# Four products of a Hamilton real part: summed on TensorE in PSUM instead of on VectorE, with the engines' orders laid anew

## The chip, the cores and the metric

The kernel runs on the 8 cores of one Trainium2 chip. The batch of 16 sequences is split: each core takes two of them (512 tokens of 128 features each) and does the whole model for them, without talking to the others. The metric is device time in microseconds of the slowest core. The kernel before takes 617.01 us (median of 3 runs, 616.55 to 617.53).

## The reference, cut to what matters

There are two outer layers. Each is `x = x + s * g`, where `s` comes from an attention-like block and `g` from a gated mixture of experts. In the first outer layer the attention-like block is itself four small layers with quaternions:

```python
def _to_quaternion(x):
    return jnp.stack([x, jnp.diff(x, axis=1, prepend=x[:, :1]), jnp.roll(x, 1, axis=2), jnp.cos(x)], axis=-1)

q, k, v = jnp.split(qkv, 3, axis=-1)
qk = _hamilton(_to_quaternion(q), _to_quaternion(k))
qkv_p = _hamilton(qk, _to_quaternion(v))
f = jnp.fft.fftn(qkv_p.astype(jnp.complex64), axes=(-3, -2))
out = jnp.fft.ifftn(f * _spectral_filter(S), axes=(-3, -2)).real
a = out[..., 0] * (1.0 + 0.1 * _modulation(S))
return a.reshape(B, S, E) @ pw + pb
```

Only the real part (`out[..., 0]`) is used. The kernel multiplies k by v first, which gives four components w0 to w3, and then needs only the real part of q times w: four products of components, two with a plus and two with a minus (the sign of one is already in how a difference of q is formed). The transforms over heads and head features, the filter and the way back become a multiplication by a constant 128x128 matrix (the Hartley matrix), then by a table, then by a second matrix that is folded into the projection's weights.

The second outer layer is local attention with 16 heads over windows of 128 tokens, and a mixture of 32 experts.

## The kernel before

**Streams.** The work of a core is cut into streams of steps. Streams a and b are the two halves (256 tokens each) of the first sequence in the four quaternion layers, c and d the two halves of the second. Stream u is all expert units of both outer layers (66 units: gate, up and down products and the gating on VectorE). Stream t is the attention of the second outer layer, first for sequence 0, then for sequence 1. Small streams do routing (p, r), weight loads (l) and the setup (s).

**What sets the order.** Each engine has a string in the table `ORDER`, one letter for each step; `take_turns` issues the next step of the stream that the letter names. An engine runs its instructions in exactly this order, and waits on semaphores for the others. Nothing is decided at run time.

**The step that is changed.** In a quaternion layer VectorE runs the steps "ham0" to "ham14" for a half. "ham0" to "ham12" (13 instructions) form w0 to w3 in the buffer `acc` as one tile of 4 x 256 columns; "ham13" multiplies it by the four components of q (128x1024); "ham14" has two instructions: components 0 and 1 minus components 2 and 3 (128x512, into `tmp`), and the sum of the two halves of that (128x256, into `z`, the first quarter of `acc`). Then TensorE multiplies `z` by `hart_w` ("hart", one product of 128x256), VectorE multiplies the result by a table into `zc` ("hart" of VectorE), TensorE projects it ("proj") and VectorE adds it to the stream ("proj"). For the first sequence these buffers are parts of one large buffer, `arena`, so its rows read `arena<-arena`; for the second they read `acc`, `tmp` and `comps`. The bank that holds the result is bT for the first sequence and bA for the second.

Every VectorE step of a half waits for the one before it on the semaphore `ham`; TensorE's "hart" waits until `HAM_OPS` instructions of the layer have signalled.

**The seam.** When a and b have done their four layers, the "join" (two multiplications and two additions on VectorE, L1018 and L1021) forms the input of the second outer layer for sequence 0. Stream t begins there. Streams c and d then still have most of their fourth layer to do.

SyncE issues the loads and the "rolls" (DMAs that shift q, k and v by one feature, L515 and L516). Late loads wait on half a's `ham` semaphore.

Of the kernel before, what the change touches and what calls it, by code (L numbers as in the profile page):

```python
# [15 lines left out]
P = 128  # L16
# [36 lines left out]
HAMS = 15  # L53
# [102 lines left out]
def has_work(engine, stream, step):  # L156
# [6 lines left out]
    if engine == "act":  # L163
# [7 lines left out]
    "pe": "abababababcddcbdsaddccabcuubauuuuuuubauuauubauuduabuubuuuuuubcaubuaududcuabcuuudcuucuudcdcduuuuuccuddubb"  # L171
           "dcuuauaububuauauababuuauabubcadbcdcudcuudccdduuucucbbcuuaaudbdbubauabadauubucuuabacbuuauuuuccuuucucububa"
           "baaubuuabuadbdabadudcdudtututttcuududuttduucututututuutttutttutttuuttuuutttutttdtdudtttuctuctdutduucuttt"
           "ututttdtcutudtuctutttuttuttttuuuutuuututcuutttuutuuttttuuttcutuuutututuuttutuuuuututtuttuuuututuuututttu"
           "tttutututuuuttuuutttuttttuttttuututuuututttuttttuututttuuutttututttttuttuutuuutttututtttuutuuuuttuuuuttt"
           "uttttuttuutututuutttutttuttuutututuutttuttttuttuutttuuutttutttutuuuttuutttututt",
    "act": "abbaababaabababapbabbccbdadddpdcbddsadcccdcuccbcudcauabuaaaabbubbudabubadbcubbaauabbadbacadcuccddccddubc"
           "cuacddudcddccdddcbdcubaaaabbbaabcuaabbabaaubbababbacdcdbuccdccddducccacuccduccbdcbbbadabbadaaadudbdbdaab"
           "babuaabbaubaacbacduccccubuabababbaabbaaddcddcdduttttduddtccdudtdutcddttttuttctccttttutttdctttttutttttttt"
           "tuttduttdtdtuttttttcttutddttctddctttttttutttttctcttuttuttttttutttccuttttttttutttttutttututtttuttuttttttt"  # L180
           "ttuttttuttttuttttttttuttutttutttttttttttuttttutttttttttttutttttttutttttttutttttutttuttttttttutttttuttttt"
           "tttttuttttttuttttttttuttttttttttttutttttutttttttutttttu",
    "dve": "abaabpbabsacbdaabpbabacdbdacbabpabpapbabababababababpdbapcubabuadccucupcucddcdcudcdcudcdcdacducabdbududc"
           "dudcdcdubdcdacucbubbaabaubababauababcacbadubabdbaubabababudbacbdaduadadcccdcucdcdcdcdcdcdcdauabcbucdcdcd"
           "cdcadubcdcdbbbabababababababababuacbcbaudababadbabuacbacaccacuccccccccucbcbcdaacudddcdudcdbucabbubaadbab"
           "ababababauabababubababadbabaubadbadauddddddcudcddbabattuddurrrurtdurtrutttudttddctducdtcddcdtdccuttdcttd"
           "cudttudtdctdcdtccdccdctccdtuctuttuttcuututctttutuutttttuttduuttuuuttututtuutuuutttudttuttucutucutuututtu"
           "utuuurtutuuttuttutrutrrtuututtutuutttuurtrttttuttuuttuttuutttuututttttuuttuttttutututttuutuuttutututuutt"
           "tuuutttuttuuttttuuuttutttuuttttutuutttuttuutttttututtututtuuttututttt",
    "pool": "abababacddcbcdbcadababdccbaddcbacdabbbacdacdccbadbabcabdabadctdttttdtcdcttttdtcttttttttttttttttttttttttt"  # L190
           "tttttttttttttt",
    "sp": "llbaalblllllcddcbaabldlclclldablablccddbabattdttdcctttttttttttttttttttttttttttttt",
# [25 lines left out]
HAM_OPS = 16  # L218
# [3 lines left out]
def program(nc, x, first, rows, attn_w, fc_w, hart, aproj_w, mproj_w, consts, consts_b, c_sel0, w_gate, w_up, w_down,  # L222
# [4 lines left out]
    with ctx:  # L227
# [128 lines left out]
        hart_w = sb("hart_w", [P, D])  # L356
# [115 lines left out]
        def _(sp):  # L472
# [12 lines left out]
            load(hart_w[:, :], hart, loaded["hart"])  # L485
# [271 lines left out]
        def _(dve):  # L757
# [113 lines left out]
            def quaternions(no, h, l, k):  # L871
# [53 lines left out]
                if k == 14:  # L925
                    tt(15, e, w[:, 0:2, :], w[:, 2:4, :], ALU.subtract)
                    tt(16, z[no][:, m], e[:, 0, :], e[:, 1, :], ALU.add)
# [169 lines left out]
        def _(pe):  # L1097
# [26 lines left out]
            def s_part(name, n):  # L1124
                if name == "hart_w":

                    pe.wait_ge(loaded["hart"], 2 * 16)
                    for l in range(L):
                        ins = mm(bC[:, l * D:(l + 1) * D], hart_w[:, :], st_pw[:, l, :], start=True, stop=True)
# [288 lines left out]
```

## Time and profile before

| | |
|---|---|
| median of 3 runs | 617.01 us (616.55 to 617.53) |
| profiled execution | 617.31 us; span of its slowest core 615.1 us |
| spans of the cores | 611.8 to 615.1 us, mean granted clock 0.93 to 0.95 |
| TensorE matmul busy | 500.4 us (81%), 2292 instructions |
| VectorE busy | 461.9 us (75%), 1237 instructions |
| ScalarE busy | 369.0 us (60%) |
| GpSimd busy | 195.4 us (32%) |
| chain that ended last | PE 42%, DVE 36%, ACT 8%, POOL 6% of the span |

Times are microseconds from the start of the span, and the rows are those of the slowest core. PE is TensorE, PEld its weight loads, DVE VectorE, ACT ScalarE, POOL GpSimd, SP SyncE. A product of 4-byte numbers shows as two MATMUL records in the trace, so a count of x2 at one place is one product of the program. The granted clock of TensorE is given as a share of 2.4 GHz; 0.50 is the lower of its two levels, 1.2 GHz, and a value in between is a mean over a stretch that had both.

The share of busy time over the whole span hides that the stages have different limits: up to the seam, while the four quaternion layers run, VectorE is the fuller engine; later it is TensorE.

### The profile page before, as it was taken

The numbers are of one execution on the slowest core, as the hardware profiler recorded it, in microseconds if no ns is written. First come the engines' busy times: TensorE is split into PE (matmuls) and PEld (weight loads), VectorE is DVE, ScalarE is ACT, GpSimd is POOL, SyncE is SP. The second block draws the span as 40 slices with busy tenths as digits, with TensorE's granted clock in tenths as the row PEclk, the third lists the DMA queues.
The fourth block names the chain that finished last, engine by engine and source line by source line (L and its number), as shares of the span: only waits on it lengthen the run. The fifth ranks groups of instructions, "written<-read, shape, count | busy, mean of one in ns | idle before, by whom it ended". The sixth has DMA issues, their size and how long they took to land.

```text
span 615.1 us, 7753 instructions; the slowest of 8 cores (611.8 to 615.1 us)
## 1 busy us (share of the span) xinstructions
PE 500.4 (81%) x2292; PEld 288.4 (47%) x2292; DVE 461.9 (75%) x1237; ACT 369.0 (60%) x860; POOL 195.4 (32%) x259
## 2 busy tenths in 40 slices
PE   2327798977767895789877999999999998989986
PEld 1215364644535462357443556554445454444543
DVE  2589999899998979975999954666886546665453
ACT  3725567555765676156767587773756566556464
POOL 4251414144262545023453133331320333332220
PEclk9755999888969797879989999999999999999999
DMA  8352102318030011000311100110111101111100
GB/s 204 95 185 96 51 0 52 102 28 279 6 107 3 23 27 53 0 1 1 80 40 36 35 18 18 35 36 0 35 36 34 31 21 36 36 34 36 35 1 18
DMA packets 18026, 30.19 MB, mean 49 GB/s; under 512 B 3200, under 2 KB 11776, under 8 KB 16832
## 3 DMA queue, kind: packets, MB, share of 16 engines
q1 hardware_dynamic: 17984, 29.69, 17.4%
q8 instruction: 19, 0.31, 0.2%
q14 instruction: 23, 0.19, 0.1%
HBM read 14.47 MB, written 0.52 MB: 24 GB/s over the span
## 4 chain that ended last, share of the span: by engine, by line
PE 42%; DVE 36%; ACT 8%; POOL 6%; issue 5%; SPq 1%; DMA 1%; DVEq 0%; POOLq 0%; ACTq 0%
DVE arena L884 8%; PE bT L1102 5%; DVE acc L884 4%; PE bC L1306 4%; PE bT L1249 4%; PE bU L1297 4%; PE bG L1286 4%; DVE tmp L884 3%; PE bT L1232 3%; DVE unit L1091 3%; PE bT L1201 3%; POOL rsA L557 2%; DVE arena L1036 2%; ACT arena L619 2%; DVE arena L1043 2%
## 5 line engine op out<-in xcount | busy, mean ns | idle before, releaser
L600 POOL TENSOR_TENSOR arena<-arena,tables 128x512 f32<-128x512 f32 x32 | 43.8, 1370 | 164.8 <-DMA arena<-arena 161.0
L884 DVE TENSOR_TENSOR arena<-arena 128x512 f32<-128x512 f32 (+2 forms) x128 | 89.8, 753 | 1.3 <-POOL arena L588 1.0
L619 ACT ACTIVATE arena<-bT 128x512 f32<-128x512 f32 (+2 forms) x112 | 53.1, 502 | 41.6 <-PE bT L1102 35.3
L1286 PE MATMUL bG<-xn_f,w_g 128*128 128x512 f32 x132 | 72.1, 629 | 6.2 <-DVE unit L1085 4.1
L1306 PE MATMUL bC<-unit,w_d 128*128 128x512 f32 x132 | 74.1, 645 | 1.4 <-DVE unit L1091 1.3
L717 ACT ACTIVATE arena<-arena,nmax 128x256 f32<-128x256 f32 (+1 forms) x128 | 59.9, 470 | 11.3 <-DVE nmax L1043 11.1
L1102 PE MATMUL bT<-first,arena 128*128 128x128 f32 x332 | 54.2, 288 | 11.3 <-ACT arena L636 8.3
L555 POOL TENSOR_TENSOR veA<-mvA,epsT 128x2 f32<-128x2 f32 x36 | 14.2, 395 | 151.8 <-DVE mvA L775 151.8
L1043 DVE CUSTOM_DVE_ANT_0 arena<-bT,consts_b 128x256 f32<-128x256 f32 (+1 forms) x128 | 42.9, 386 | 23.4 <-PE bT L1201 23.3
L1102 PEld LDWEIGHTS bT<-first,arena 128*128 128x128 f32 x332 | 38.4, 145 | 37.7 <-issue 19.7
L1091 DVE TENSOR_TENSOR unit<-bU,unit 128x512 f32<-128x512 f32 x66 | 45.3, 686 | 8.6 <-PE bU L1297 4.9
L610 POOL TENSOR_TENSOR arena<-arena 128x512 f32<-128x512 f32 x32 | 44.7, 1415 | 5.8 <-POOL arena L600 3.0
L1297 PE MATMUL bU<-unit,w_u 128*128 128x512 f32 x64 | 35.7, 641 | 7.2 <-DVE unit L1083 7.2
L1249 PE MATMUL bT<-arena 128*64 128x128 f32 (+1 forms) x320 | 31.4, 323 | 12.3 <-ACT arena L619 11.1
L1249 PEld LDWEIGHTS bT<-arena 128*64 128x64 f32 x320 | 20.9, 136 | 37.5 <-issue 21.1
L1055 DVE TENSOR_TENSOR arena<-bT,arena 128x256 f32<-128x256 f32 x32 | 13.5, 422 | 30.9 <-ACT arena L619 30.9
L1297 PE MATMUL bU<-xn_f,w_u 128*128 128x512 f32 x68 | 35.6, 605 | 0.0
L884 DVE TENSOR_TENSOR tmp<-comps 128x512 f32<-128x512 f32 x48 | 34.8, 739 | 0.3
L1201 PE MATMUL bT<-arena 64*128 64x256 f32 (+1 forms) x256 | 33.0, 375 | 1.8 <-DVE nmax L1043 1.4
L557 POOL TENSOR_TENSOR rsA<-veA,nhalf 128x2 f32<-128x2 f32 x36 | 33.3, 924 | 2.8
L884 DVE TENSOR_TENSOR acc<-acc,tmp 128x512 f32<-128x512 f32 x48 | 33.9, 724 | 0.2
L707 ACT ACTIVATE arena<-bT 128x512 f32<-128x512 f32 x32 | 19.1, 598 | 23.4 <-PE bT L1232 22.0
(198 smaller groups left out, 1059.6 us busy)
## 6 DMA issues: line engine op xcount, KB each, us to landing
arena<-arena SPq DMA_DIRECT2D x128, 64.0 KB, 2.0
arena<-arena SPq DMA_DIRECT2D x8, 240.0 KB
comps<-comps SPq DMA_DIRECT2D x8, 240.0 KB
w_a<-in_w_qkv SPq DMA_DIRECT2D x1, 1536.0 KB, 8.0
w_g<-in_gate_w SPq DMA_DIRECT2D x1, 1088.0 KB, 8.3
w_u<-in_up_w SPq DMA_DIRECT2D x1, 1088.0 KB, 9.3
w_d<-in_down_w SPq DMA_DIRECT2D x1, 1088.0 KB, 11.4
w_fc<-in_fc_w SPq DMA_DIRECT2D x1, 1024.0 KB, 9.8
```

The lines of the kernel that those rows point to most:

```text
L557: ins = nc.gpsimd.tensor_tensor(rs, ve, nhalf[:, 0:k], ALU.pow)
L619: return nc.scalar.activation(dst, src, ACT.Copy)
L717: ins = nc.scalar.activation(live, live, ACT.Exp, bias=nmax[:, h, w:w + 1], scale=-1.0, accum_out=rsum[:, w, h:h + 1])
L884: V_.tensor_tensor(dst, i0, i1, op).then_inc(ham[no][h], 1)
L1043: ins = V_.tensor_tensor_reduce(probs[:, h, w, f:], b[:, k * 2 * WIN + f:(k + 1) * 2 * WIN], maskb[:, f:], -1.0, -MASKED, ALU.add, ALU.min ...
L1091: V_.tensor_tensor(hu, bU[:, :], s_h, ALU.mult).then_inc(h_ready, 1)
L1102: return nc.tensor.transpose(dst, src, ident[0:k, 0:k])
L1201: ins = mm(t_bank(s)[:, ((k + 1) * 2 - n) * WIN:(k + 1) * 2 * WIN], Q[f, w * WIN:(w + 1) * WIN], Kk[f, (w + 1 - n) * WIN:(w + 1) * WIN], s ...
L1249: mm(b[h * DH:(h + 1) * DH, to * WIN:(to + wide) * WIN], V[:, key, h, :], probsT[:, h, at * WIN:(at + wide) * WIN], start=i == 0, stop=i = ...
L1286: mm(bG[:, :], g, xn_f[n][:, :], start=True, stop=True).then_inc(g_full, 1)
L1297: mm(bU[:, :], up, xn_f[n][:, :] if layer else xw, start=True, stop=True).then_inc(u_full, 1)
L1306: ins = mm(bC[:, :], down, hu, start=first, stop=last)
```

## The change

The two instructions of "ham14" go; HAMS and HAM_OPS are 14. The Hartley matrix is loaded together with its negative (`hart_w` is now 128 x 2 x 128). TensorE's "hart" multiplies the four components of `acc`, the first two with the matrix and the last two with the negative, and adds all four products in the same bank. The order strings of all five engines are new.

```diff
@@ -50,7 +50,7 @@
 SEG_ENDS = [n - 1 for n in SEG_STARTS[1:]] + [len(UNITS) - 1]
 LAYER0_UNITS = NB * UNITS0
 TB = 3
-HAMS = 15
+HAMS = 14
 R0_CHUNKS, R1_CHUNKS = 4, 6
 
 LOADS, PAUSES = 15, 64
@@ -215,7 +215,7 @@
 ROPE_AT = {t: n for n, t in enumerate(ROPE_ORDER)}
 
 ANGLES = {"kv": (slice(1, 3), 0), "q": (slice(0, 1), 1)}
-HAM_OPS = 16
+HAM_OPS = 14
 R0_STEPS, R0_TOP, R1_STEPS = 14, 1, 27
 
 
@@ -353,7 +353,7 @@
 
         st_rows = unit[:, 0:2, :].rearrange("p n (l d) -> p n l d", l=L)
         st_pw = tmp[1][:, 1, :].rearrange("p (l n) -> p l n", l=L)
-        hart_w = sb("hart_w", [P, D])
+        hart_w = sb("hart_w", [P, 2, D])
 
 
         loaded = {n: sem("loaded_" + n) for n in ("first", "rows", "attn", "fc", "hart", "mproj", "consts", "experts0",
@@ -482,7 +482,7 @@
             load(first_sb[:, :], first, loaded["first"])
             load(w_att[:, :, :, :], attn_w, loaded["attn"])
             load(w_fc[:, :, :], fc_w, loaded["fc"])
-            load(hart_w[:, :], hart, loaded["hart"])
+            load(hart_w[:, :, :], hart, loaded["hart"])
             load(st_pw, aproj_w, loaded["hart"])
             load(st_rows, rows.unsqueeze(0).to_broadcast([P, 2, L, D]), loaded["rows"])
 
@@ -922,9 +922,6 @@
                     dve.wait_ge(diffed[no][h], angle_no(l, "q") + 1 + h)
                     dve.wait_ge(rolled_q[no][h], 32 * (l + 1))
                     tt(14, w, a, w, ALU.mult)
-                if k == 14:
-                    tt(15, e, w[:, 0:2, :], w[:, 2:4, :], ALU.subtract)
-                    tt(16, z[no][:, m], e[:, 0, :], e[:, 1, :], ALU.add)
 
             def r_part(name, n, k):
 
@@ -1126,7 +1123,7 @@
 
                     pe.wait_ge(loaded["hart"], 2 * 16)
                     for l in range(L):
-                        ins = mm(bC[:, l * D:(l + 1) * D], hart_w[:, :], st_pw[:, l, :], start=True, stop=True)
+                        ins = mm(bC[:, l * D:(l + 1) * D], hart_w[:, 0, :], st_pw[:, l, :], start=True, stop=True)
                     ins.then_inc(hp_mm, 1)
 
             def a_part(n, h, name, l):
@@ -1171,7 +1168,8 @@
                         ins = mm(whole[:, i * HT:(i + 1) * HT], w_att[:, l, "qkv".index(which), :], xf[ws][:, m],
                                  start=True, stop=True)
                 if name == "hart":
-                    ins = mm(bank, hart_w[:, :], z[ws][:, m], start=True, stop=True)
+                    for k in range(4):
+                        ins = mm(bank, hart_w[:, k // 2, :], acc[ws][:, k, m], start=k == 0, stop=k == 3)
                 if name == "proj":
                     ins = projection(bank, tile_nos, [zc[ws]], [w_hp[:, l, :]], rows_b[:, 0, l, :])
                 if name == "gate_T":
@@ -1371,7 +1369,7 @@
         "rows": np.stack([i["L0_attn_aproj_b"], i["L0_attn_mproj_b"]]),
         "attn_w": i["L0_attn_attn_w"].reshape(L, D, H, 3, HD).transpose(1, 0, 3, 2, 4).reshape(D, L, 3, D),
         "fc_w": i["L0_attn_fc_w"].transpose(1, 0, 2),
-        "hart": hartley(),
+        "hart": np.stack([hartley(), -hartley()], 1),
         "aproj_w": i["L0_attn_aproj_w"].transpose(1, 0, 2),
         "mproj_w": i["L0_attn_mproj_w"].reshape(L, FC, P, D).transpose(2, 0, 1, 3),
     }, {
```

Each of the five strings of `ORDER` is replaced; one line of one of them, before and now:

```diff
-    "sp": "llbaalblllllcddcbaabldlclclldablablccddbabattdttdcctttttttttttttttttttttttttttttt",
+    "sp": "lablllllllabddccbaballcddcballabclcdlbadlbattcdtctdtttttttttttttttttttttttttttttt",
```

Three places of the new orders. The first is VectorE in layer 3 of the first sequence, from the "ham13" of b (the first row of 128x4x256) to the "hart" of a (the row that reads bT0). Before:

```order
L884 TENSOR_TENSOR arena<-arena 128x4x256
L884 TENSOR_TENSOR arena<-arena 128x2x256
L884 TENSOR_TENSOR acc<-acc,tmp 128x2x256
L884 TENSOR_TENSOR arena<-arena 128x2x256
L884 TENSOR_TENSOR arena<-arena 128x256
L884 TENSOR_TENSOR arena<-arena 128x4x256
L1009 TENSOR_TENSOR arena<-bT1,consts 128x256
L884 TENSOR_TENSOR arena<-arena 128x2x256
L884 TENSOR_TENSOR arena<-arena 128x256
L1091 TENSOR_TENSOR unit<-bU,unit 128x512
L1012 TENSOR_TENSOR xr0<-bT1,xr0 128x256
L1009 TENSOR_TENSOR arena<-bT0,consts 128x256
```

The same place now:

```order
L884 TENSOR_TENSOR arena<-arena 128x4x256
L884 TENSOR_TENSOR arena<-arena 128x2x256
L884 TENSOR_TENSOR arena<-arena 128x4x256
L884 TENSOR_TENSOR tmp<-comps 128x2x256
L1006 TENSOR_TENSOR arena<-bT1,consts 128x256
L884 TENSOR_TENSOR acc<-acc,tmp 128x2x256
L1088 TENSOR_TENSOR unit<-bU,unit 128x512
L884 TENSOR_TENSOR tmp<-comps 128x2x256
L1006 TENSOR_TENSOR arena<-bT0,consts 128x256
L1009 TENSOR_TENSOR xr0<-bT1,xr0 128x256
```

The pairs 128x2x256 and 128x256 of "ham14" are gone. Between b's "ham13" and its "hart" stand a row of a, a's "ham13" and a row of half d; between a's "ham13" and its "hart" one more row of d, b's "hart", another row of d, an expert's row and a third row of d. The first projection (xr0) now comes after both "hart" steps.

The second place is TensorE at the same point: b's Hartley step writes bT1, a's bT0. Before:

```order
L1297 MATMUL bU<-unit,w_u0 128x512
L1174 MATMUL bT1<-arena,hart_w 128x256
L1286 MATMUL bG<-xn_f1,w_g0 128x512
L1116 MATMUL bT1<-rows_b,share 128x256
L1120 MATMUL bT1<-w_hp,arena 128x128 x2
L1174 MATMUL bT0<-arena,hart_w 128x256
L1102 MATMUL bT1<-first,gate_f0 128x128 x2
L1116 MATMUL bT0<-rows_b,share 128x256
L1120 MATMUL bT0<-w_hp,arena 128x128 x2
```

Now:

```order
L1295 MATMUL bU<-unit,w_u0 128x512
L1172 MATMUL bT1<-arena,hart_w 128x256 x4
L1172 MATMUL bT0<-arena,hart_w 128x256 x4
L1113 MATMUL bT1<-rows_b,share 128x256
L1117 MATMUL bT1<-w_hp,arena 128x128 x2
L1113 MATMUL bT0<-rows_b,share 128x256
L1117 MATMUL bT0<-w_hp,arena 128x128 x2
L1284 MATMUL bG<-xn_f1,w_g0 128x512
L1291 MATMUL bU<-gates1,sel0 128x512
```

Eight products stand one behind another, and the gate product of the experts that stood between the two halves now follows both projections.

The third place is SyncE at the start of the kernel, behind the loads that wait for nothing. `arena<-arena` with 2x256 columns is the roll of a half's keys and values, with 256 columns that of its queries. Before:

```order
L474 DMA consts<-in_consts 128x544
L515 DMA arena<-arena 120x2x256
L516 DMA arena<-arena 8x2x256
L515 DMA arena<-arena 120x2x256
L516 DMA arena<-arena 8x2x256
L515 DMA arena<-arena 120x256
L516 DMA arena<-arena 8x256
L474 DMA consts_b<-in_consts_b 128x384
L515 DMA arena<-arena 120x256
L516 DMA arena<-arena 8x256
L474 DMA w_mp<-in_mproj_w 128x2048
```

Now:

```order
L515 DMA arena<-arena 120x2x256
L516 DMA arena<-arena 8x2x256
L474 DMA consts<-in_consts 128x544
L474 DMA consts_b<-in_consts_b 128x384
L474 DMA w_mp<-in_mproj_w 128x2048
L474 DMA sel0<-in_c_sel0 96x1024
L474 DMA w_g0<-in_w_gate 128x2048
L474 DMA w_u0<-in_w_up 128x2048
L474 DMA w_d0<-in_w_down 128x2048
L515 DMA arena<-arena 120x256
L516 DMA arena<-arena 8x256
L515 DMA arena<-arena 120x256
```

The rolls of the queries have moved behind the five loads, of which the last waits for the ninth product of half a.

## Rows read from the trace of the kernel before

**Rows 1.** Windows, all engines: stretch, its length, busy time of each (count), clock, DMA

```profile
core 4: us, PE busy (x) PEld busy (x) DVE busy (x) ACT busy (x) POOL busy (x), PEclk, DMA share, GB/s
40.00:282.00 242.00, 187.54 (x736) 114.33 (x737) 221.70 (x496) 138.54 (x280) 83.03 (x133) 0.87 0.18 55
282.00:360.00 78.00, 66.79 (x328) 38.78 (x326) 72.14 (x207) 56.18 (x132) 26.32 (x27) 0.98 0.15 38
...
360.00:616.00 256.00, 233.58 (x1192) 126.62 (x1190) 148.97 (x469) 154.50 (x410) 71.62 (x57) 0.99 0.11 28
```

**Rows 2.** Line L1021, the join's additions: durations in ns, first and last start

```profile
L1021 DVE TENSOR_TENSOR x<-arena,x x2: 425/427/429, 281.2 to 282.0; 128x256 f32<-128x256 f32 x2
```

**Rows 3.** Waits of VectorE, 40 to 282 us: total us, times, longest

```profile
DVE xr L1012 <- PE bT L1120: 6.2, 7, 1.5
DVE unit L1091 <- PE bU L1297: 3.7, 2, 1.9
DVE acc L1009 <- PE bA L1174: 2.8, 1, 2.8
...
DVE arena L1009 <- PE bT L1174: 1.0, 1, 1.0
```

**Rows 4.** Timeline of VectorE, layer 0 of d and c: start, duration, instruction

```profile
95.91 1.21 DVE L884 TENSOR_TENSOR acc<-comps,acc 128x1024 f32<-128x1024 f32 x1
97.05 0.68 DVE L884 TENSOR_TENSOR tmp<-acc 128x512 f32<-128x512 f32 x1
97.76 0.43 DVE L884 TENSOR_TENSOR acc<-tmp 128x256 f32<-128x256 f32 x1
98.10 0.69 DVE L884 TENSOR_TENSOR tmp<-acc 128x512 f32<-128x512 f32 x1
98.82 0.42 DVE L884 TENSOR_TENSOR acc<-tmp 128x256 f32<-128x256 f32 x1
99.28 0.42 DVE L1009 TENSOR_TENSOR acc<-bA,consts 128x256 f32<-128x256 f32 x1
```

**Rows 5.** Tile hart_w, matmuls: durations, first and last start

```profile
L1174 PE MATMUL bT<-arena,hart_w x16: 379/483/634, 58.7 to 260.9; 128*128 128x256 f32 x16
...
L1174 PE MATMUL bA<-acc,hart_w x16: 379/379/483, 98.6 to 349.9; 128*128 128x256 f32 x16
```

**Rows 6.** Windows of line L1174 alone: PE busy, PEld busy, clock, DMA

```profile
280.00:300.00 20.00, 0.00 (x0) 0.00 (x0) 1.00 0.11 27
...
340.00:360.00 20.00, 1.29 (x4) 0.68 (x4) 1.00 0.11 27
```

**Rows 7.** Timeline of TensorE, at the half clock, then at the full

```profile
268.12 1.91 PE L1297 MATMUL bU<-unit,w_u 128*128 128x512 f32 x2
269.82 0.64 PE L1102 MATMUL bT<-first,arena 128*128 128x128 f32 x2
...
272.82 1.03 PE L1181 MATMUL bT<-arena,w_fc 128*128 128x256 f32 x4
273.69 0.59 PE L1174 MATMUL bA<-acc,hart_w 128*128 128x256 f32 x2
```

**Rows 8.** Timeline of VectorE at the start

```profile
22.77 1.09 DVE L860 CAST rows_b<-unit 128x1024 bf16<-128x1024 f32 x1
...
27.86 1.23 DVE L884 TENSOR_TENSOR arena<-arena 128x1024 f32<-128x1024 f32 x1
```

**Rows 9.** Timeline of SyncE, then DMA issues with their median time to landing

```profile
49.46 0.33 SPq L474 DMA_DIRECT2D w_d<-in_w_down  x1
59.77 0.95 SPq L515 DMA_DIRECT2D comps<-comps  x1
...
arena<-arena SPq DMA_DIRECT2D x128, 64.0 KB, 2.0
...
w_d<-in_w_down SPq DMA_DIRECT2D x1, 1024.0 KB, 4.8
```

**Rows 10.** Waits of TensorE, 40 to 300 us

```profile
PE bA L1102 <- ACT tmp L636: 10.6, 5, 4.6
PE bT L1105 <- issue: 8.5, 1, 8.5
```

More of the change, by code:

```diff
@@ L177 @@
[L177 to L182, printed above, removed]
@@ L190 @@
-    "pool": "abababacddcbcdbcadababdccbaddcbacdabbbacdacdccbadbabcabdabadctdttttdtcdcttttdtcttttttttttttttttttttttttt"
+    "pe": "aabbabababscdcddcdcabdabuuabcuuuubuuubuauauuuabuuabucuuuduuauububaubduadcuucuuuduucdcuuucducduuuucdcdubd"
+           "cbaauuubuuauabuababuuuauubabcdcbdauuucuddccdcuducucbuucbdauabdbubauabaduaucbubauuabcuuauuuuuuccuccuubaba"
+           "uububaubauadbadbadududuutdcttuttucdutducuudututtuuttuuutttutttttututuututttuttdttdudtttuutductuuutdcutct"
+           "tdttttutcuutdtutuutttcttutttuutuututuuutcuutttututtuuttutucttuuuutttuuuututtuuuuututtuttuuuutuuuuttutttu"
+           "tttutututuuuttuuutttuttttuttttuutuuuttuutttuttttuututuuttuutttuttttttutututuuututtutttttuutuuuuttuuuuttt"
+           "utttttutuututtuuutttuttttutuututuututttuttttttuuuttutuutttutttutuuuttuutttututt",
@@ new lines @@
+    "act": "ababababaaabbabaabbbdccdabpdcdcddacpcbsdcdudubbdcauccauaabbaabbuuadbduabbbbacuaacbbaaubddacucccddccdduuc"
+           "bcddcaddcdccdccdudbbuaaaabbaabbdcuababaaabbubbbaubcacdaddccdccdduucbcccacducccdbcbbbdababdadaaaudbdbdaba"
+           "bbaabubbauaaaucabcccccuubdbbaaabbaabbaauddddcddttctutddtcudcdccdutddtdttttutttctdttttuttctttttuttttttttt"
+           "utcduttdtduttttttddttttutdtcdcttttttutttcttttttctcutttutttttttttuctttutcttttutttttutttuutttttuttuttttttt"
+           "ttuttttuttttuttttttttutttuttuttttttttttuttttuttttttttttttutttttttutttttutttttttutttuttttttttutttttuttttt"
+           "tttttttutttuttttttttttttutttttttttuttttttutttttttuttttu",
@@ new lines @@
+    "dve": "abaabbabpaaacbbadbpbsabababaccabddbabpababapababpbpapbudbabuapcududddudccdcudcddcudcdadabubccucucdcdcudc"
+           "cbcduadbcduccbbubabaauababubabababcucddabaubababaaabudbcbacaacccucdddcdudcudcdcdcadabcbcdcuddcdcddacubdc"
+           "cddbbbubaabababababababacbcabubadabadaubcabbcaccaauccccccccucbccbcaaducddddudbdccubbbaubauaababababababa"
+           "baubabababaadbdudabbaaducdddddudddbcbaatutuddrrrurtudurtctttuddtttrudtudddtcddttddttcuttddtucdtdcdctccdc"
+           "ccdctcdcutcuctuttuttctuuccttututtutttttutuututtuuttututtutuuuttuttutduttuutudctuuutucttuutuuurtutuuttutt"
+           "urturtrututututtuutttuurtrttttuttuuttuttuuttutuuttuttttututttttutututtuututtuttuututuutttuututtuttuutttt"
+           "ututututtuuttttuuttutttutuutttttuttututtutuuttututttt",
@@ L191 @@
+    "pool": "ababaabdcbcdcdbadabcbbaadccdcdcdbaabbacdbcadcbadcbababcabdadctdtttdtctdttcttdttctttttttttttttttttttttttt"
            "tttttttttttttt",
-    "sp": "llbaalblllllcddcbaabldlclclldablablccddbabattdttdcctttttttttttttttttttttttttttttt",
+    "sp": "lablllllllabddccbaballcddcballabclcdlbadlbattcdtctdtttttttttttttttttttttttttttttt",
 }
```

13 lines of the change are left out of this document (removed).

## The prediction

> **What bounds the kernel now.** I read the windows first, because the two engines that matter change places. From 40 us to 282 us VectorE is busy for 221.70 of 242 us (92%), TensorE for 187.54 (77%) at a mean granted clock of 0.87; from 360 us to the end TensorE is busy for 233.58 of 256 us and VectorE for 148.97 [rows 1]. So the first layer is VectorE's and the rest TensorE's. The seam is the join of the first batch element: the add that makes its input of the second layer starts at 281.2 and 282.0 us [rows 2], and every step of stream t hangs on it. What VectorE saves before the seam pulls all behind it forward, as long as nothing else becomes late. Then the waits of VectorE in the first stretch: the largest are 6.2 us for the projection, 3.7 us for an expert product and, for the Hartley result itself, one wait of 2.8 us and one of 1.0 us [rows 3]. They are few: VectorE is short of time there, not of input.
>
> **What is removed.** Per half (a, b, c, d) and layer two VectorE instructions go, "ham14": a subtraction of 128x512 and an addition of 128x256. Two such pairs stand in a row from 97.05 to 99.28 us, 2.23 us, so 1.11 us a pair [rows 4]. There are 16 (4 halves, 4 layers). The first batch element's Hartley products run from 58.7 to 260.9 us, all eight halves before the seam; of the second's, 98.6 to 349.9 us [rows 5], none run from 280 to 300 us and two (four records, two for each product) from 340 to 360 us [rows 6], so six lie before. Before the seam VectorE gets 14 x 1.11 = 15.5 us back, after it 2 x 1.11 = 2.2 us.
>
> **What is added.** Each Hartley step has four products instead of one: 48 more of 128x256. At the full clock two of them take 272.82 to 273.69 us, 0.435 us each; at the half clock a product of 128x512 takes 268.12 to 269.82 us, 1.70 us, so 0.85 us for 256 columns [rows 7]. Three more cost 1.30 us at 2.4 GHz and 2.55 us at 1.2 GHz. A mean of 0.87 is the half clock in 26% of the time, which gives 1.63 us, and 14 x 1.63 = 22.8 us before the seam. TensorE has 242 - 187.54 = 54.5 us without a matmul there. After the change 54.5 - 22.8 - 15.5 = 16 us would be left of a stretch of 226 us, if all of VectorE's gain came through. It fits, but TensorE would then be as full as VectorE, and both work through fixed orders.
>
> **The cover of the longer product.** The result is due 1.11 us sooner on VectorE and takes 1.30 to 2.55 us longer on TensorE, so the instructions that stand on VectorE between "ham13" and "hart" decide. In layer 3 of the first element the new order puts 128x512, 128x1024, 128x512 there for b, and 128x512, 128x256, three of 128x512 for a. By 0.69, 1.21 and 0.42 us [rows 4] that is 2.6 and 3.2 us. Four products take 1.74 us at the full clock, and a's, which begin 1.9 us after b's, are done 1.7 us after a's "ham13": no wait. At the half clock b's take 3.4 us (0.8 us late), and a's stand behind them and end at 6.8 us, against VectorE's arrival at 1.9 + 3.2 + 0.8 = 5.9 us: 0.9 us late. A boundary of two halves thus loses 0 or 1.7 us. I take 1.0 us, the smaller wait that before shows on this result [rows 3], for it also stands for the expert products that now queue behind eight products in a row. Seven boundaries (four of a with b, three of c with d) cost 7 us; the bounds are 0 and 12 us.
>
> **After the seam.** Two pairs less give at most 2.2 us (from 282 to 360 us VectorE is busy for 72.14 of 78 us); six products more cost 6 x 0.435 = 2.6 us where TensorE is the bound [rows 1]. I take their difference, 0.4 us of loss, with -2.2 and +2.6 us as ends.
>
> **What the new orders move.** Three moves could cost something; I put them at nothing. First, the copies that split the bias rows stood ahead of the first "ham" step, from 22.77 to 27.86 us [rows 8]; they now stand behind the third. Their time stays, and the first step waits for the roll of its keys instead. 2 us either way. Second, SyncE now issues the rolls of the first queries behind five loads, the last of which waits for the ninth product of half a. Before, it went out at 49.46 us, and the next issue, of the second element's roll, only at 59.77 us [rows 9]. The rolls of a and b take four issues; behind the load's landing of 4.8 us, or in the 2.0 us of a small swap [rows 9], a's lands 4 to 7 us after that ninth product. In the new order VectorE has nine instructions of 0.69 us and two groups of the router in between, over 6 us. It is hidden, by little: 0 to 1 us. Third, the Hartley load is 64 KB larger; the bias rows, which are loaded behind it, were used at 22.77 us [rows 8], and nothing on the chain is later by more than 0.4 us, which the copies' new place hides.
>
> **Sum.** -15.5 + 7 + 0.4 = -8.1 us on the profiled execution of 617.31 us (span 615.1 us and 2.2 us around it), 609.2 us; that execution lies 0.3 us above the median of 617.01 us, so the forecast is 608.9 us. Its own range is 604 to 613 us: covers between 3 and 11 us.
>
> **Rivals.**
> All comes through. Every quad is covered, TensorE's half-clock stretches grow fewer because it has more to do, and the seam moves by all of 15.5 us. For it: the waits on the Hartley result are 3.8 us in all [rows 3], and TensorE has 54.5 us free. Against it: 16 us of room in 226 us. Time: 617.0 - 15.5 - 1 = 600.5 us, range 598 to 604. The Trainium skill, "Trace Analysis", section "Identifying the Most-Contended Engine", says that the busy share of matmuls is no good measure of TensorE's headroom, and that the share of weight loads is one of two better ones; it would be read here as room enough. What the trace shows of that is 114.33 us of weight loads in 242 us, 47%, against 77% for the matmuls [rows 1]; I do not follow it further, because with products of four bytes the matmuls follow each other at 0.435 us without a gap [rows 7], so here the matmul column is the time that is taken.
>
> The cover is lost. If the two halves stand at the half clock at most boundaries, and the projections behind them come later too, a boundary costs 2.2 us and not 1.0 us: 15.4 us in seven, all of the gain. For it: the largest single wait on this result was 2.8 us [rows 3], and the half clock is granted just where TensorE waits for VectorE's run of products. Against it: the orders put work between. Time 617 us, range 613 to 618.2.
>
> TensorE becomes the bound of the first layer too; this one is slower. Its place is the stretch from 40 us to the seam, its price the 22.8 us of added products. It decides once more than 54.5 - 22.8 = 31.7 us of TensorE's idle time cannot be filled, since the rest is then too little for the new work. For it: much of that time is not VectorE's to shorten: 10.6 us in five waits for ScalarE's normalised rows and 8.5 us in one wait at a bf16 transpose [rows 10]. Against it: the waits for VectorE's products shrink with the removed pairs. If 36 us cannot be filled, the stretch grows by 4.3 us, with 0.4 us behind the seam 622 us.
>
> That the change does not do what it says I leave out: each half loses its two instructions and gains three products in the order of both engines.
>
> **How the numbers follow.** Forecast 0.48, all comes through 0.16, cover lost 0.22, TensorE bound 0.14. About 0.2% (1.2 us) is what a measurement of this kernel can tell from no change: below 615.8 us is faster, up to 618.2 us the same. Of the lost cover I put 0.12 below 615.8 us and 0.10 within. So faster 0.76, same 0.10, slower 0.14. The range goes from 601 us, which leaves out half of the second case, to 618.5 us, which leaves out the last.
>
> **What would show it.** In the profile after, the adds of the join should start near 273 us (before 281.2 us), 264 to 267 us if all comes through. VectorE's busy time falls by 16 to 18 us and TensorE's rises by 15 to 25 us; the stretch from 40 us to the join should show TensorE above 85% busy. The waits of "hart" on VectorE should sum to 5 to 9 us. The forecast is wrong if the join comes no earlier than 279 us, if the time behind the join changes by more than 4 us either way, or if the rolls of the queries hold VectorE at "ham13" of layer 0 for more than 1 us.

## The result, and the profile after

The changed kernel takes 601.43 us (median of 4 runs, 600.43 to 603.82); the kernel before took 617.27 us in the same session. The ratio is 0.973, 95% interval 0.967 to 0.979. In a later session it was 0.970 (0.961 to 0.979). The gain of 15.8 us is twice the 8.1 us that I forecast, and the time is that of the rival "all comes through" (600.5 us). Where fewer runs of a kernel are given below than were made, the others fell into a state in which the cores of a die run at a lower clock, and they are left out.

The join first, as in [rows 2]. This is the changed kernel's line of the join's additions on its slowest core (durations in ns, first and last start; L1018 is L1021 of before):

```profile
L1018 DVE TENSOR_TENSOR x<-arena,x x2: 425/425/425, 260.7 to 262.2; 128x256 f32<-128x256 f32 x2
```

On the slowest core it starts 20.5 us sooner than before, but these are two different cores, and the join spreads over 4 us from core to core. The median over the eight cores is 278.05 us before and 260.35 us after. So I work the account out for one core, core 0. Its join in the kernel before, then in the changed one:

```profile
L1021 DVE TENSOR_TENSOR x<-arena,x x2: 426/426/426, 278.3 to 279.1; 128x256 f32<-128x256 f32 x2
```

```profile
L1018 DVE TENSOR_TENSOR x<-arena,x x2: 424/424/424, 260.0 to 261.4; 128x256 f32<-128x256 f32 x2
```

And core 0's windows up to its join, before and after (stretch, length, busy time of PE, PEld, DVE, ACT, POOL with counts, granted clock, DMA share, GB/s):

```profile
0.00:40.00 40.00, 12.31 (x40) 8.57 (x40) 18.99 (x68) 19.78 (x39) 14.36 (x42) 0.78 0.56 165
40.00:278.00 238.00, 183.69 (x732) 112.00 (x732) 220.93 (x493) 137.11 (x278) 83.81 (x133) 0.88 0.19 57
```

```profile
0.00:40.00 40.00, 12.97 (x48) 9.71 (x48) 22.07 (x73) 18.50 (x38) 16.39 (x43) 0.81 0.62 167
40.00:260.00 220.00, 187.22 (x802) 122.23 (x803) 202.30 (x460) 135.60 (x276) 79.88 (x129) 0.94 0.20 62
```

The third number is VectorE's. Up to the join it works 18.99 + 220.93 = 239.9 us before and 22.07 + 202.30 = 224.4 us after: 15.5 us less, the 14 pairs. It is idle for 21.0 us before 40 us and for 17.1 us from there to 278 us in the kernel before; after, for 17.9 us and 17.7 us. The start gained 3.1 us, and the idle time behind 40 us, where I had set aside 7 us for the longer products, rose by 0.6 us: -15.5 - 3.1 + 0.6 = -18.0 us between the two window ends, 278 and 260 us. With each core counted to its own join, the medians of the eight cores are close to this: 15.2 us less work, 2.6 us less idle time up to 40 us and 0.5 us more behind it. In the later profile of the changed kernel the last is 2.0 us less. TensorE works only 3.5 us longer, with 70 matmul records more (42 products are 84; eight records of other products now come before 40 us, and six behind the join), and its clock is 0.94 instead of 0.88.

Behind the join core 0 needs 335.4 us (595.4 - 260.0) and needed 335.6 us (613.9 - 278.3). The medians of the eight cores are 335.2 us before, 337.2 us after and 335.8 us in the later profile, so most cores lose a little there. The slowest core gained less than core 0, as the spans show (core, span, mean granted clock):

```profile
core 0: 595.4 us, clock 0.962
...
core 4: 600.1 us, clock 0.951
...
core 7: 601.7 us, clock 0.953
```

Six cores end within 2 us of one another; cores 4 and 7 reach the join with the rest (261.4 and 260.7 us), need 338.7 and 341.0 us behind it, and have the lowest mean clocks (the others 0.961 to 0.965). So the span of the slowest core fell by only 13.4 us in this execution, which is the slowest of its four (603.82 us); the median of the four fell by 15.8 us. Why those two cores were granted less I can't say.

The waits of VectorE from 40 to 262 us, on the slowest core (total us, times, longest), answer to [rows 3]:

```profile
DVE acc L1006 <- PE bA L1172: 3.5, 3, 3.0
DVE xr L1009 <- PE bA L1117: 3.4, 4, 1.9
DVE arena L1006 <- PE bT L1172: 3.0, 2, 1.8
DVE xr L1009 <- PE bT L1117: 1.8, 3, 0.7
```

L1006 is the Hartley result: 6.5 us in five waits, 3.8 us before. The projection (L1009) waits 5.2 us, less than the 6.2 us for its bT bank alone before; the expert product, 3.7 us before, is no longer among the large ones. VectorE waits in other places, not for longer.

### The profile page after: what moved, and what is told of

The parts are those of the page before. It is cut to its first block, busy times and chain, and to the rows that moved or that the text cites. A ratio compares the mean times of both kernels' runs of the same rounds, so it can differ in the third digit from the quotient of the medians.

```text
span 601.7 us, 7910 instructions; the slowest of 8 cores (595.4 to 601.7 us)
## 1 busy us (share of the span) xinstructions
PE 510.9 (85%) x2388; PEld 304.9 (51%) x2388; DVE 448.9 (75%) x1205; ACT 365.4 (61%) x857; POOL 196.4 (33%) x259
## 3 DMA queue, kind: packets, MB, share of 16 engines
q1 hardware_dynamic: 17984, 29.75, 17.7%
## 4 chain that ended last, share of the span: by engine, by line
PE 48%; DVE 31%; POOL 6%; ACT 6%; issue 5%; SPq 2%; DMA 2%; DVEq 0%; POOLq 0%
DVE arena L884 6%; PE bT L1099 5%; PE bG L1284 5%; PE bT L1247 5%; PE bU L1295 4%; PE bT L1230 4%; PE bC L1304 4%; PE bT L1199 3%; DVE arena L1033 3%; DVE acc L884 3%; DVE unit L1088 3%; DVE tmp L884 3%; POOL rsA L557 2%; PE bT L1234 2%; DVE arena L1040 2%
## 5 line engine op out<-in xcount | busy, mean ns | idle before, releaser
L884 DVE TENSOR_TENSOR arena<-arena 128x512 f32<-128x512 f32 (+1 forms) x112 | 80.3, 769 | 2.2 <-ACT arena L680 1.4
L1284 PE MATMUL bG<-xn_f,w_g 128*128 128x512 f32 x132 | 70.6, 617 | 8.1 <-DVE unit L1082 6.4
L1304 PE MATMUL bC<-unit,w_d 128*128 128x512 f32 x132 | 68.9, 603 | 5.2 <-DVE unit L1088 5.2
L717 ACT ACTIVATE arena<-arena,nmax 128x256 f32<-128x256 f32 (+1 forms) x128 | 60.0, 471 | 11.4 <-DVE nmax L1040 11.3
L1040 DVE CUSTOM_DVE_ANT_0 arena<-bT,consts_b 128x256 f32<-128x256 f32 (+1 forms) x128 | 43.1, 386 | 18.0 <-PE bT L1199 17.8
L1052 DVE TENSOR_TENSOR arena<-bT,arena 128x256 f32<-128x256 f32 x32 | 13.5, 422 | 44.5 <-ACT arena L619 44.5
L1247 PE MATMUL bT<-arena 128*64 128x128 f32 (+1 forms) x320 | 33.5, 340 | 7.7 <-ACT arena L619 6.5
L742 ACT ACTIVATE unit<-bG 128x512 f32<-128x512 f32 x32 | 19.0, 593 | 24.8 <-PE bG L1284 20.1
L1295 PE MATMUL bU<-unit,w_u 128*128 128x512 f32 x64 | 33.1, 598 | 1.1 <-DVE unit L1080 1.1
L1075 DVE SCALAR_TENSOR_TENSOR unit<-unit,bG 128x512 f32<-128x512 f32 x34 | 23.1, 679 | 14.5 <-ACT unit L745 14.5
L745 ACT ACTIVATE unit<-bG 128x512 f32<-128x512 f32 x34 | 20.2, 595 | 22.3 <-PE bG L1284 20.5
```

The costliest lines, as they stand in the source:

```text
L717: ins = nc.scalar.activation(live, live, ACT.Exp, bias=nmax[:, h, w:w + 1], scale=-1.0, accum_out=rsum[:, w, h:h + 1])
L884: V_.tensor_tensor(dst, i0, i1, op).then_inc(ham[no][h], 1)
L1040: ins = V_.tensor_tensor_reduce(probs[:, h, w, f:], b[:, k * 2 * WIN + f:(k + 1) * 2 * WIN], maskb[:, f:], -1.0, -MASKED, ALU.add, ALU.min ...
L1247: mm(b[h * DH:(h + 1) * DH, to * WIN:(to + wide) * WIN], V[:, key, h, :], probsT[:, h, at * WIN:(at + wide) * WIN], start=i == 0, stop=i = ...
L1284: mm(bG[:, :], g, xn_f[n][:, :], start=True, stop=True).then_inc(g_full, 1)
L1295: mm(bU[:, :], up, xn_f[n][:, :] if layer else xw, start=True, stop=True).then_inc(u_full, 1)
```

## The experiments

Two theories stood at the start. By "room", TensorE has space for the products and the order matters little; by "orders", the new strings are what makes the products cheap. Each ratio is to the kernel before, run on the same chip; joins are medians over the eight cores.

| arithmetic | orders | ratio (95%) | join, us |
|---|---|---|---|
| before | before | 1 | 278.1 |
| four products | before | 1.017 (1.013 to 1.022) | 284.2 |
| before | new | 1.003 (1.001 to 1.005); 0.993 (0.989 to 0.997) | 279.4; 276.0 |
| four products | new | 0.973 (0.967 to 0.979) | 260.4 |

**The new arithmetic in the old orders.** All five strings are those of before, with the letters of "ham14" struck out of VectorE's; the rest is the changed kernel. One of the strings:

```diff
-    "sp": "lablllllllabddccbaballcddcballabclcdlbadlbattcdtctdtttttttttttttttttttttttttttttt",
+    "sp": "llbaalblllllcddcbaabldlclclldablablccddbabattdttdcctttttttttttttttttttttttttttttt",
```

> The changed arithmetic (four products on TensorE, no ham14) in the orders of the kernel before, with only the ham14 steps struck from VectorE's string. Theory 'room' (the removed pairs come through whole because TensorE had idle time and a higher clock once it has more to do; the orders matter little): 600 to 604 us, join near 261 us. Theory 'orders' (a quad needs work between ham13 and hart on VectorE, which the old orders do not have, so about half is lost there, and the new orders give it back): 607 to 613 us, join near 268 us, waits of VectorE on the Hartley result 8 us or more before the join.

Measured: 630.2 us (628.5 to 631.0), ratio 1.017 (1.013 to 1.022). It is slower than before, which neither theory had. Its waits of VectorE from 40 to 285 us, and its window:

```profile
DVE acc L1006 <- PE bA L1172: 13.0, 6, 4.1
DVE arena L1006 <- PE bT L1172: 12.7, 7, 4.9
```

```profile
40.00:285.00 245.00, 197.89 (x818) 127.50 (x819) 205.14 (x467) 138.47 (x280) 81.80 (x133) 0.90 0.18 55
```

VectorE's work has gone (205.14 us), but thirteen waits stand before the 14 results, 25.7 us in all. Neither engine is full: TensorE works 81% of the stretch. The longest wait is at the end of layer 0, here on TensorE (start, duration, instruction) and on VectorE (with the wait and its releaser in brackets):

```profile
58.22 5.35 PE L1172 MATMUL bT<-arena,hart_w 128*128 128x256 f32 x16
```

```profile
58.07 0.69 DVE L868 SCALAR_TENSOR_TENSOR comps<-comps 128x512 f32<-128x512 int32 x1
63.69 0.76 DVE L1006 TENSOR_TENSOR arena<-bT,consts 128x256 f32<-128x256 f32 x2 [4.93 <-PE bT L1172]
```

The eight products of both halves take 5.2 us (the next matmul starts at 63.41), 0.65 us each, at a granted clock of 0.66. VectorE is at its last instruction when they begin, and then stands still. The same place in the changed kernel:

```profile
53.14 3.62 PE L1172 MATMUL bT<-arena,hart_w 128*128 128x256 f32 x16
56.59 1.02 PE L1284 MATMUL bG<-xn_f,w_g 128*128 128x512 f32 x2
```

```profile
53.50 1.21 DVE L884 TENSOR_TENSOR arena<-arena 128x1024 f32<-128x1024 f32 x1
...
55.68 1.01 DVE L836 TENSOR_TENSOR r_hit<-consts,r_idf 128x64 f32<-128x64 f32 x1
56.61 0.41 DVE L1006 TENSOR_TENSOR arena<-bT,consts 128x256 f32<-128x256 f32 x1
```

Here the eight products take 3.45 us, at the full clock (granted 1.00), and the router's small instructions stand on VectorE while they run. The result comes without a wait.

**Products alone, in the old orders.** The kernel before, with its Hartley product issued four times in its place, each time with the same operands:

```diff
                 if name == "hart":
-                    ins = mm(bank, hart_w[:, :], z[ws][:, m], start=True, stop=True)
+                    for k in range(4):
+                        ins = mm(bank, hart_w[:, :], z[ws][:, m], start=True, stop=True)
```

> The kernel before with its Hartley product simply done four times over in the same place (each overwrites the last): the cost of TensorE's added work alone, nothing taken from VectorE. Theory 'room': TensorE's idle time before the join (54.5 us) takes it, and its mean clock up to the join rises from 0.87 to 0.90 or more; 617 to 621 us. Theory 'orders': each boundary waits 1 to 2 us longer for the result, with seven boundaries before the join, 624 to 632 us.

Measured: 631.9 us, ratio 1.021 (1.016 to 1.026), join 287.8 us, 9.7 us later than before. Its waits on the result:

```profile
DVE acc L1009 <- PE bA L1175: 7.7, 6, 2.9
DVE arena L1009 <- PE bT L1175: 6.7, 6, 1.7
```

That is 14.4 us. The kernel above differs from this one by the 14 removed pairs; its join is 3.6 us sooner, and its waits on the result are 11.3 us longer. Of 15.5 us of removed work, 11.3 us turned into waiting. The Trainium skill, "Perfetto Trace Analysis", section "Identifying the Most-Contended Engine", says to take the engine with the highest occupancy and optimize it first. VectorE is that engine up to the join (92% [rows 1]), and in the old orders relieving it gave back less than a quarter of what was taken off.

**The new orders with the old arithmetic.** HAMS, HAM_OPS, "ham14" and the single product are back; the strings are the new ones, with "ham14" of VectorE put in behind "ham13":

```diff
-HAMS = 14
+HAMS = 15
...
-HAM_OPS = 14
+HAM_OPS = 16
```

> The old arithmetic (ham14 on VectorE, one product) in the new orders, each ham14 put right behind its ham13. Theory 'room': the new orders alone are worth nothing, 616 to 620 us. Theory 'orders': they carry 6 to 8 us of the gain by themselves, 608 to 612 us.

Measured: 620.8 us, ratio 1.003 (1.001 to 1.005). Now TensorE waits for VectorE (its waits from 40 to 280 us; L1174 is the Hartley product, L1116 the projection):

```profile
PE bT L1174 <- DVE arena L884: 12.3, 5, 3.9
PE bT L1116 <- DVE arena L1009: 7.1, 4, 4.3
PE bA L1174 <- DVE acc L884: 5.3, 3, 3.9
```

In the kernel before the same three are 10.0 us in all, not 24.7 us:

```profile
PE bT L1116 <- DVE arena L1009: 4.9, 5, 1.3
PE bT L1174 <- DVE arena L884: 3.8, 4, 1.6
...
PE bA L1174 <- DVE acc L884: 1.3, 1, 1.3
```

One may object that "ham14" right behind "ham13" pairs two dependent steps, so I ran it also one step later:

> The old arithmetic in the new orders once more, with each ham14 one step behind its ham13 and not right behind it (the first try, 621.0 us, made the three instructions follow each other). If the new orders help the old arithmetic at all, it shows here: under 614 us. If they are only right together with the removed pairs: 617 to 622 us.

Measured: 617.7 us (615.7 to 618.7), ratio 0.993 (0.989 to 0.997), join 276.0 us. So the new orders alone are worth between -2 and 4 us; they are made for an arithmetic without "ham14".

**One product in the new orders.** The changed kernel with only the first of the four products; the other three components are left out of the sum.

```diff
-                    for k in range(4):
-                        ins = mm(bank, hart_w[:, k // 2, :], acc[ws][:, k, m], start=k == 0, stop=k == 3)
+                    ins = mm(bank, hart_w[:, 0, :], acc[ws][:, 0, m], start=True, stop=True)
```

> The changed kernel with only the first of the four products (the other three components are left out). Its VectorE work and orders are those of the changed kernel, so the difference to 601.4 us is the price of the three added products there. Theory 'room': their price is only what lies behind the join, 0 to 3 us: 598 to 602 us, and the mean clock up to the join falls back below 0.92. Theory 'orders' (the cover is what the price hangs on): with perfect covers the same, with my forecast's 1 us a boundary 7 us less: 592 to 595 us.

Measured: 597.5 us (597.0 to 599.2), ratio 0.965 (0.960 to 0.969), join 259.8 us. Against the later of the two kernels above, only "ham14" is missing: 0.993 - 0.965 is 0.0286 of 617 us, 17.6 us, with some 4 us either way by the two intervals, and 16 pairs of 1.11 us are 17.8 us. (Against the earlier one it is 23.6 us.) The joins differ by 16.2 us, for 14 pairs of 15.5 us. So in the new orders the removed work comes through whole. Against the changed kernel three products are missing in each step: 0.965 to 0.973 or 0.970 in its two sessions, 3 to 5 us, with the joins about 1 us apart at most. The price lies behind the join, where the median core needs 333.1 us here and 337.2 or 335.8 us there. Its window up to the join on its slowest core, core 3 (from core to core TensorE's work up to the join is 173.8 to 180.3 us, with medians of 176.5 us and a clock of 0.91):

```profile
40.00:260.00 220.00, 180.57 (x720) 110.34 (x720) 203.85 (x463) 135.30 (x276) 78.12 (x130) 0.89 0.20 62
```

**The cover taken away.** The changed kernel, but on VectorE each half's "hart" follows its own "ham13" at once; the other steps keep their order. One piece of the string, around the end of layer 0:

```diff
-    "dve": "abaabbabpaaacbbadbpbsabababaccabddbabpababapababpbpapbudbabuap...
+    "dve": "abaabbabpaaacbbadbpbsabababaccabddbabpababapabaabpbbppudbabuap...
```

> The changed kernel, its orders kept but for one thing: on VectorE each hart step stands right behind its own ham13, so nothing covers the four products (in the changed kernel 2 to 6 instructions do). Theory 'cover' (the four products cost only what VectorE's order doesn't cover; the first four runs showed 25.7 us of waits on the Hartley result in the old orders against 6.5 us in the new): each of the 14 quads before the join is now waited for, 1.74 us at the full clock, so waits on the result of 25 to 35 us and 620 to 630 us. Theory 'fit' (all engines' orders only fit together, the place of this one step matters little): 602 to 608 us.

Measured: 647.7 and 649.2 us (the kernel before 617.9 to 621.3 us beside it), join 301.9 us. Its waits on the result:

```profile
DVE arena L1006 <- PE bT L1172: 23.2, 8, 4.8
DVE acc L1006 <- PE bA L1172: 16.7, 6, 4.1
```

39.9 us in 14 waits, 2.9 us each; the join moved by 41.5 us. The cover theory had the direction and about half of the size. Without what stands between "ham13" and "hart", this arithmetic loses more at the join than the new orders bring it over the old ones (24 us).

**Can the cover be put into the old orders?** The first experiment again, with "hart" and the projection of VectorE moved up to three steps later in 14 of 16 places. By the cover theory this should bring most of the gain; by "fit", waits only change their place.

> The changed arithmetic in the orders of before (the kernel that took 630.2 us), with VectorE's steps hart and proj each moved up to three steps later (14 of 16; the last layer of c and d stays). Theory 'cover': the 25.7 us of waits fall to about 10 us and the time to 614 to 620 us, though not to 601, as the other engines' orders still expect VectorE 17 us busier. Theory 'fit': 626 to 632 us, the waits only move to the projection.

Measured: 628.8 us, ratio 1.013 (1.008 to 1.019), join 287.9 us. The waits on the result fell from 25.7 to 1.7 us, and these are the largest now (40 to 290 us):

```profile
DVE xr L1009 <- PE bT L1117: 10.6, 11, 1.5
DVE unit L1088 <- PE bU L1295: 4.6, 5, 1.9
DVE acc L884 <- ACT comps L680: 4.5, 2, 2.5
DVE arena L868 <- ACT arena L670: 4.4, 3, 2.6
DVE xr L1009 <- PE bA L1117: 3.9, 5, 1.0
```

Every step behind the moved one is late: the projection, the experts, then the next layer's inputs from ScalarE. Fit had the time and the place of the waits. Cover alone is not enough: by the strings, 82 steps of VectorE stand between "ham13" and "hart" in the 14 places before the join, against 45 in the first experiment and 52 in the changed kernel, and yet the join came no sooner. The other strings were laid for the old times of this one; that no other change of this string alone would help is not shown. A small change in the new orders did little as well: in the changed kernel I moved b's "hart" one or two steps later in layers 1 and 3 of the first sequence.

```diff
-            "cbcduadbcduccbbubabaauababubabababcucddabaubababaaabudbcbacaacccucdddcdudcudcdcdcadabcbcdcuddcdcddacubdc"
+            "cbcduadbcduccbbubabaauababubabababcucddabaubababaaaubdbcbacaacccucdddcdudcudcdcdcadabcbcdcuddcdcddacubdc"
...
-            "baubabababaadbdudabbaaducdddddudddbcbaatutuddrrrurtudurtctttuddtttrudtudddtcddttddttcuttddtucdtdcdctccdc"
+            "baubabababaaddubdabbaaducdddddudddbcbaatutuddrrrurtudurtctttuddtttrudtudddtcddttddttcuttddtucdtdcdctccdc"
```

> The changed kernel with two of VectorE's 16 hart steps, those of half b in layers 1 and 3 that waited 1.83 and 1.21 us in its profile, one and two steps later. Theory 'cover' (each hart step on its own): 1 to 3 us faster than the changed kernel. Theory 'fit' (a delay of the hart step is paid by the projection behind it): within 1 us of it, with the two waits moved to the projection.

Measured: 600.9 us (599.4 to 608.2), ratio 0.974 (0.957 to 0.991), against 0.970 (0.961 to 0.979) for the changed kernel in the same session; the joins are at 259.1 and 258.7 us. The two waits of bT (3.0 us) are gone, and the projections wait 6.2 us instead of 5.2 us.

**Eight products.** The changed kernel with its four products run twice over.

```diff
-                    for k in range(4):
-                        ins = mm(bank, hart_w[:, k // 2, :], acc[ws][:, k, m], start=k == 0, stop=k == 3)
+                    for k in range(8):
+                        ins = mm(bank, hart_w[:, k % 4 // 2, :], acc[ws][:, k % 4, m], start=k % 4 == 0, stop=k % 4 == 3)
```

> The changed kernel with the four products done twice over (the second group overwrites the first): 64 more products of 128x256, 27.8 us more of TensorE at the full clock, 24.4 us before the join, and each result 1.74 us later than its order covers. Theory 'cover': the covers of 2 to 4 us are now short by about 1 us for each half: 14 to 20 us of new waits, 614 to 624 us. Theory 'room' (TensorE's idle time takes any work, as the three added products cost only 4 us): 604 to 608 us, of which 3.5 us behind the join.

Measured: 624.6 and 625.7 us (the kernel before as above), join 278.8 us. Its waits on the result:

```profile
DVE arena L1006 <- PE bT L1172: 12.9, 7, 3.6
DVE acc L1006 <- PE bA L1172: 12.0, 6, 4.8
```

Three added products cost nothing that shows at the join, four more 18.5 us, of the 24.4 us that they take at the full clock. The new orders cover four products and not eight.

**The start.** Two moves that I had put at nothing. First the bias-row copies, back ahead of the first "ham" step (letter "s"):

```diff
-    "dve": "abaabbabpaaacbbadbpbsabababaccabddbabpababapababpbpap...
+    "dve": "abaabbabpsaaacbbadbpbabababaccabddbabpababapababpbpap...
```

> The changed kernel with the copies of the bias rows back in front of the first ham step on VectorE, where they stood before (5.1 us of copies). If the earlier start of the first ham steps (3 us more VectorE work done by 40 us) is a part of the gain by itself: 603 to 605 us, with the join 2 to 3 us later. If the copies only fill another gap: 600.5 to 602.5 us.

Measured: 604.4 and 605.1 us (before as above), join 261.0 us, VectorE's work by 40 us 22.21 us against 21.63 us. The time lies in the range of the first theory, but the join is only 0.6 us later than in the first profile of the changed kernel and 2.3 us later than in the second. So a gain of the copies' new place is not shown, and one of up to 2 us is not excluded. Then SyncE's old string in the changed kernel, run beside the changed kernel itself:

```diff
-    "sp": "lablllllllabddccbaballcddcballabclcdlbadlbattcdtctdtttttttttttttttttttttttttttttt",
+    "sp": "llbaalblllllcddcbaabldlclclldablablccddbabattdttdcctttttttttttttttttttttttttttttt",
```

> The changed kernel with SyncE's string of before (rolls of the first queries ahead of the loads, b's first roll ahead of a's, tables of constants first). If the earlier start on VectorE (about 3 us more work done by 40 us than in before) comes from SyncE's order: 2 to 4 us slower than the changed kernel, with the join as much later. If SyncE's order is neutral: within 1 us of it.

> The changed kernel unchanged, as the yardstick of the three kernels beside it: 0.970 to 0.979 of before.

Measured: 605.6 to 609.1 us, ratio 0.978 (0.966 to 0.989), against 599.2 to 604.2 us and 0.970 for the changed kernel. The intervals overlap, but the joins are 264.7 and 258.7 us and differ on every core. The first "ham" step on VectorE, with the old string of SyncE and then in the changed kernel:

```profile
25.85 1.23 DVE L884 TENSOR_TENSOR arena<-arena 128x1024 f32<-128x1024 f32 x1 [3.40 <-DMA arena<-arena]
```

```profile
22.98 1.23 DVE L884 TENSOR_TENSOR arena<-arena 128x1024 f32<-128x1024 f32 x1 [1.14 <-ACT arena L680]
```

With the old string the step waits 3.40 us for the roll of its keys, a DMA; with the new one the roll is there, and ScalarE ends the wait 2.9 us sooner. A second wait appears with the old string between 40 and 265 us, for a roll of the second sequence:

```profile
DVE acc L884 <- DMA comps<-comps: 2.2, 1, 2.2
```

3 us at the start and 2.2 us here are most of the 6 us at the join. The new strings of VectorE or TensorE with the other engines' old ones were not tried.

## Why the prediction was right or wrong

**The bound.** Right in the new orders: the time of the first layer is set by VectorE up to the join, and the gain lies there. Behind the join the median core lost 2.0 us, in the later profile 0.6 us; I had a loss of 0.4 us, with 2.6 us as its end.

**What is removed.** Right: 15.5 us forecast up to the join, 15.5 us fewer on VectorE. That it comes through whole, 17.6 us (give or take 4 us) of 17.8 us over all 16 pairs, holds in the new orders alone. Over the whole kernel VectorE's busy time fell by 13.5 us (461.9 to 448.4 us, medians of the cores), and not by the 16 to 18 us that I named as a sign: behind the join 32 multiplications of 128x512 in stream t (L1036, now L1033) take 0.91 us each instead of 0.76 us on core 0. Why is not shown.

**What is added.** The count is right, the size too large. I took 1.63 us for three products, at a clock of 0.87, and forecast 22.8 us more work on TensorE. From the experiment with one product to the changed kernel, the Hartley products' own busy time up to the join grows from 9.5 to 27.3 us (medians of the cores): 17.8 us for 14 times three products, 1.27 us each time, which is the full-clock price. The other matmuls take less, 159.2 us instead of 166.9 us, while the clock rises from 0.91 to 0.94. TensorE's work as a whole grows by 10.8 us, from 176.5 to 187.3 us. From the kernel before to the changed one it grows by 7.1 us over the whole span, where I had named 15 to 25 us as a sign.

**The cover of the longer product.** This step failed: 7 us set aside, and between -2.0 and 0.6 us measured. It has two errors. The sum of the waits on the result, forecast at 5 to 9 us, is 6.5 us, so the row came out; but I charged it in whole, though 3.8 us of it were there before, and though the projections and the experts now wait less. A wait has to be charged net: with one product in the same orders VectorE waits 1.1 us for the result, and with four 6.5 us, but its idle time from 40 us to the join is 16.3 us with one and 17.8 or 15.3 us with four (medians, the two profiles). And I counted with half-clock products at a boundary, where the profile after has eight products in 3.45 us. My list of what stands between "ham13" and "hart" was read at layer 3; at layer 0, with the router in between, the cover is complete. The waits that are left sit where little stands between, as at the second sequence's last result before the join (two groups of TensorE, then VectorE):

```profile
253.17 1.89 PE L1172 MATMUL bA<-acc,hart_w 128*128 128x256 f32 x8
254.90 1.89 PE L1179 MATMUL bT<-arena,w_fc 128*128 128x256 f32 x8
```

```profile
251.37 0.68 DVE L1088 TENSOR_TENSOR unit<-bU,unit 128x512 f32<-128x512 f32 x1
255.10 0.42 DVE L1006 TENSOR_TENSOR acc<-bA,consts 128x256 f32<-128x256 f32 x1 [3.04 <-PE bA L1172]
```

**What the new orders move.** Wrong in sign: I put SyncE's order at nothing, with a risk of 0 to 1 us, and looked only at the queries' rolls, which moved back. The keys' rolls moved ahead, which was worth 3 us at the start; SyncE's whole new string was worth 6 us at the join. I also had the first "ham" step wait for the roll of its keys; in the changed kernel it waits 1.14 us for ScalarE and not for the roll. The risk itself was read rightly: VectorE waits 0.48 us at layer 0's "ham13". I put the copies' place at nothing, and neither a gain nor a loss by it is shown.

**The rivals.** "All comes through" has the time (600.5 us) and most of the mechanism: the products are covered, the half-clock stretches grew fewer, the join moved by all of the pairs; that it moved by 2 to 3 us more is the start, which no rival had. That its time came out within 1 us is in part luck, since this gain at the join was about made up by 0.6 to 2.0 us lost behind it. I gave it 0.16, for 16 us of room in 226 us. The Trainium skill's rule on TensorE's headroom ("Perfetto Trace Analysis", "Identifying the Most-Contended Engine"), which I had set aside, pointed the same way: its weight-load share went from 47% to 122.23 of 220 us, 56%, on core 0, with the join where the removed work puts it. But the first experiment had the same room, and was slower than before; so neither share decides here. "The cover is lost" describes by its waits what the new arithmetic does in the old orders (+1.7%). "TensorE becomes the bound" showed in neither order with four products: TensorE works 81% of the stretch in the old one and 85% in the new. The range began at 601.0 us; the median of the four runs is just inside it, while the ratio of 0.973 on 617.01 us gives 600.4 us, just below it.

**What stays open.** With four products the old and the new orders differ by 24 us at the join (284.2 and 260.4 us). SyncE's string is 6 us of it, by its effect in the changed kernel. How the rest divides among the other four strings can't be told from these runs; the waits on the result (25.7 and 6.5 us) point to the fit of VectorE and TensorE. The clock differs too: up to the join it is 0.89 in the old orders and 0.94 in the new, and TensorE's work is 198.0 and 187.3 us (medians). What of the 24 us is the order itself and what is the clock that comes with it, no run separates. None of the variants that compute the same result was faster than the changed kernel beyond the noise.

## What to carry to other kernels

Where each engine works through a fixed order, moving work from one to another had no price of its own here: the same edit added 11 us in the orders laid for the old work and took 16 us off with the orders laid anew. So ask of each moved result what its consumer does meanwhile, place by place, and charge a new wait only net of the waits that it replaces. Of a queue that is reordered, look at what moved ahead as closely as at what moved back.

## What the runs showed of the hardware

Added products paid for a part of themselves in clock, which I had put into a rival of 0.16. With one product a step the granted clock from 40 us to the join is 0.91 (median of the cores, which lie from 0.89 to 0.93), with four it is 0.94 (0.92 to 0.95), and with eight 0.96 (0.95 to 0.98). The window of the kernel with eight products, on its slowest core:

```profile
40.00:282.00 242.00, 210.46 (x916) 143.33 (x916) 203.95 (x464) 135.99 (x277) 76.82 (x130) 0.95 0.18 57
```

From one product to four TensorE's work in that stretch rises by 10.8 us (8.9 us by the later profile), for 42 products that at 0.435 us each [rows 7] are 18.3 us; the other matmuls take 7.7 us less (8.7 us). In the old orders, where TensorE waits for VectorE and VectorE for TensorE in turn, four products came with a clock of 0.89, against 0.88 with one, and at the end of layer 0 eight in a row took 5.2 us at 0.66 instead of 3.45 us at 1.00.
